# Group-norm and dynamic 3x3 convolution: f moved behind the first output unit, group sums a step ahead, VectorE takes every output unit

## The chip, the cores and the metric

The kernel runs on one core of one Trainium2 chip. The metric is the device time of one execution in microseconds. The kernel before takes 516.79 us, the median of three runs (516.51 to 518.01).

## The reference

For each of N = 32 images of 256 channels and 48x48 pixels, in float32:

```
xn   = group_norm(x, 32 groups, eps 1e-5)
f    = relu(Wc @ xn + bc)                         # 1x1, 256 -> 64 channels
gk1  = relu(Wc @ mean(xn) + bc)                   # 64 values
sk   = relu(Wc @ blockmax3x3(xn) + bc)            # 64 channels x 9 blocks of 16x16 pixels
dynW = relu(Wck[:,0]*(gk1*Wkk + bkk) + Wck[:,1]*sk + bck)   # a 64x64x3x3 kernel for this image
y    = conv3x3(f, dynW, pad 1) + b_ad
out  = x + Wf @ y + bf                            # 1x1, 64 -> 256 channels
```

The mean over xn is nearly zero and the maxima are taken from x itself; the normalisation is folded into the weights of the 1x1 product (`wcn_t`) and its bias (`f_bias`).

## The kernel before, in words

One image after the other flows through all five engines. An image lies in `X` in a ring of seven slots, as two halves t = 0, 1 of 128 channels each. Every engine's program is written out by hand; the waits are on counting semaphores. With i the number of the loop step, TensorE (PE) convolves image i, projects image i+1 and makes the output of image i-1. Its blocks are named here and in the prediction:

- **C0, C1, C2** (`conv_main`, line 1065): the three terms f_hi x dyn_hi, f_hi x dyn_lo, f_lo x dyn_hi of the convolution for 20 of the 24 rows of each half image, 36 matmuls each, float16, on four 64x64 tiles of the array, into banks 0 and 1. C0(i) needs `dyn_hi` and `f_hi` of image i and `y_main` of image i-1, C1 needs `dyn_lo`, C2 needs `f_lo`.
- **R** (`conv_rest`, line 1116): the remaining rows in the middle of the image, 108 matmuls of 192 columns, into banks 6 and 7, from `stack` and `upper`, which DMAs fill out of `f_hi` and `f_lo`.
- **F** (`project_f`, line 1142): f of image i+1, float32, 128 rows by 64 columns of the array (two tiles side by side), 24 instructions in three chunks, into banks 2 to 4. It needs `wcn_t`.
- **U0 to U5** (`unit`, line 1177): the output product, float32 on four 64x64 tiles, in six units of a half t and a piece of `Y`: two wide pieces of 2x480 pixels and a narrow one of 2x192. The table `OUT_UNITS` gives half, piece and first bank of each.
- **S** (`group_sums`, line 1289; for the first images `group_squares`, line 1270, and `group_means`, line 1259): group sums of the channels' means and squares, a few columns into bank 5.

VectorE (DVE) takes block maxima (lines 891 and 904), leaves the output units out of PSUM and adds them to `X` (`leave`, line 815), sums R into `Y` (926), and turns group sums into variance, inverse deviation and `wcn_t` (932 to 947). ScalarE (ACT) makes channel means (581) and squares (568), the root (633), `f_hi` and the full f (660, 666), copies the main part of y into `Y` (`y_main_out`, 558), makes `dyn_hi` and its full value (679, 681), and leaves one unit in six into `lone` (547), which GpSimd (POOL) then adds to `X` (472). For image 2 alone `y_main_out` is VectorE's. POOL also makes the dynamic weights (492 to 497), `dyn_lo` (519) and `f_lo` (507). SyncE (SP) issues all DMAs: loads five images ahead, stores one behind, and the copies into `stack`. The last two images have unit tables of their own.

Of the kernel before, what the change touches and what calls it, by code (L numbers as in the profile page):

```python
# [37 lines left out]
CHUNKS = 3  # L38
# [97 lines left out]
def build(nc, x, consts, out):  # L136
# [3 lines left out]
    with ctx:  # L140
# [156 lines left out]
        def units(n):  # L297

            return {N - 2: PENULT_UNITS, N - 1: LAST_UNITS}.get(n, OUT_UNITS)

        def aided(n):

            if n < UNAIDED or n == N - 3:
                return ()
            return {N - 2: PENULT_AIDED, N - 1: LAST_AIDED}.get(n, AIDED)

        def direct(n):

            order = ORDER if n < N - 2 else range(UNITS)
            return tuple(k for k in order if k not in aided(n))  # L310
# [26 lines left out]
        def unit_at(bank):  # L337

            return SHARED_AT if bank == SHARED else 0

        def unit_psum(piece, bank):
            at = unit_at(bank)
            return ps[:, bank:bank + 2, at:at + PIECES[piece][1]]
# [8 lines left out]
        def _(sp):  # L352
# [22 lines left out]
            def store_unit(n, k):  # L375
                t, piece, _ = units(n)[k]
# [63 lines left out]
        def _(pool):  # L440
# [28 lines left out]
            def add_to_x(n, k, t, piece, bank):  # L469
# [39 lines left out]

            def weights_low(n):  # L510
# [27 lines left out]
        def _(act):  # L538
# [4 lines left out]
            def leave(n, k, t, piece, bank):  # L543
                wait(act, added, evacuations(n, k) - 2)
                act.wait_ge(out_mm, count(n, k + 1, UNITS))
                act.wait_ge(bias_known, HALVES)
                nc.scalar.activation(unit_lone(n, k), unit_psum(piece, bank), ACT.Identity,
# [211 lines left out]
        def _(dve):  # L759
# [50 lines left out]
            def leave(n, k, t, piece, bank):  # L810
                dve.wait_ge(out_mm, count(n, k + 1, UNITS))
# [3 lines left out]
                nc.vector.scalar_tensor_tensor(out=out, in0=unit_psum(piece, bank), scalar=out_bias[:, t:t + 1],  # L815
# [566 lines left out]
```

## Time and profile before

| | us |
|---|---|
| median of three runs | 516.79 |
| profiled execution | 518.17 |
| its span | 516.5 |
| PE busy | 495.9 (96%) |
| ACT busy | 448.8 (87%) |
| DVE busy | 404.5 (78%) |
| POOL busy | 345.6 (67%) |
| on the chain that ended last | PE 91% |

The span is the profiled execution from the first to the last instruction, 1.7 us less than its time. PE's granted clock is full from 40 us on. The first steps of the loop, up to 88.6 us, are unlike the rest: the pipeline fills there, and the tables differ. From there to the last two images the step repeats itself.

### The profile page before, as it was taken

How to read it: one execution, taken by the hardware profiler on the slowest of the kernel's cores; microseconds unless marked ns; L12 is line 12 of the kernel's file. 1: busy time of each engine (PE TensorE's matmuls, PEld its weight loads, DVE VectorE, ACT ScalarE, POOL GpSimd, SP SyncE). 2: the span in 40 equal slices, each digit the busy share in tenths (PEclk: the TensorE clock that was granted, in tenths of full speed). 3: DMA queues.
4: the chain of work that ended last, by engine and by line, in shares of the span. 5: the costliest groups of instructions: out<-in, count | busy, mean ns of one | idle time of the engine just before them, and what ended most of it. 6: DMA issues, size and time to landing. Idle time of an engine off the chain costs nothing.

```text
span 516.5 us, 18046 instructions
## 1 busy us (share of the span) xinstructions
PE 495.9 (96%) x7690; PEld 289.5 (56%) x7690; DVE 404.5 (78%) x654; ACT 448.8 (87%) x512; POOL 345.6 (67%) x231
## 2 busy tenths in 40 slices
PE   4898999999999999999999999999999999999993
PEld 2354656555665555566655555665555566555571
DVE  6779898788787878878888887787888778787554
ACT  5679999999999999999999999999999999997321
POOL 5133775676676767667676776777677667776743
PEclk9789999999999999999999999999999999999997
DMA  8955577998888889987988998888899988555477
GB/s 339 419 206 198 211 295 296 355 369 333 321 309 311 305 341 368 345 322 293 331 320 318 362 361 297 311 329 302 318 371 347 336 312 328 203 198 198 193 285 277
DMA packets 48863, 157.92 MB, mean 306 GB/s; under 512 B 4752, under 2 KB 15888, under 8 KB 48784
## 3 DMA queue, kind: packets, MB, share of 16 engines
q1 hardware_dynamic: 48784, 156.78, 80.1%
q8 instruction: 61, 1.00, 0.8%
q14 instruction: 18, 0.15, 0.1%
HBM read 75.94 MB, written 75.50 MB: 293 GB/s over the span
## 4 chain that ended last, share of the span: by engine, by line
PE 91%; DVE 3%; DMA 2%; ACT 2%; issue 1%; POOL 1%; DVEq 0%; SPq 0%
PE ps L1065 34%; PE ps L1142 25%; PE ps L1177 23%; PE ps L1116 7%; DMA stack<-f_lo 1%; PE ps L1078 1%; PE ps L1289 1%; DVE X L815 1%; DMA const<-consts 1%; DVE strips L871 1%; POOL f_lo L507 0%; ACT unused L568 0%; ACT f L666 0%; DVE feats L891 0%; ACT dyn_hi L687 0%
## 5 line engine op out<-in xcount | busy, mean ns | idle before, releaser
L815 DVE SCALAR_TENSOR_TENSOR X<-ps,out_bias,X 128x960 f32<-128x960 f32 (+1 forms) x162 | 157.1, 975 | 21.4 <-PE ps L1177 21.3
L1177 PE MATMUL ps<-Y,const 64*64 64x480 f32 (+1 forms) x1536 | 142.6, 487 | 0.6 <-DVE X L815 0.5
L1142 PE MATMUL ps<-X,wcn_t 128*64 128x384 f32 (+1 forms) x768 | 133.3, 497 | 0.8 <-DVE wcn_t L947 0.8
L568 ACT ACTIVATE unused<-X,neg_mean 128x2304 bf16<-128x2304 f32 x60 | 132.0, 2201 | 0.4 <-DVE neg_mean L958 0.4
L581 ACT ACTIVATE unused<-X 128x2304 bf16<-128x2304 f32 x60 | 126.6, 2110 | 0.0
L891 DVE TENSOR_REDUCE feats<-X 128x6 f32<-128x1536 f32 x64 | 109.3, 1744 | 0.0
L472 POOL TENSOR_TENSOR X<-X,lone 128x960 f32<-128x960 f32 x30 | 67.1, 2238 | 49.0 <-DVE wcn_t L947 41.8
L1142 PEld LDWEIGHTS ps<-X,wcn_t 128*64 128x64 f32 x768 | 52.9, 138 | 72.2 <-issue 68.9
L507 POOL TENSOR_TENSOR f_lo<-f,f_hi 128x1152 f16<-128x1152 f32 x32 | 71.2, 2224 | 22.1 <-ACT f L666 22.1
L1177 PEld LDWEIGHTS ps<-Y,const 64*64 64x64 f32 x1536 | 61.1, 133 | 21.1 <-DVE Y L926 11.1
L1065 PE MATMUL ps<-f_hi,dyn_hi 64*64 64x480 f16 x1152 | 68.5, 372 | 3.7 <-ACT dyn_hi L687 2.7
L519 POOL TENSOR_TENSOR dyn_lo<-dyn_b,dyn_hi 128x576 f16<-128x576 f32 x32 | 41.1, 1285 | 40.3 <-ACT dyn_hi L679 40.1
L1065 PE MATMUL ps<-f_hi,dyn_lo 64*64 64x480 f16 x1152 | 67.0, 368 | 0.1
L1065 PE MATMUL ps<-f_lo,dyn_hi 64*64 64x480 f16 x1152 | 67.0, 372 | 0.0
L1065 PEld LDWEIGHTS ps<-f_hi,dyn_hi 64*64 64x64 f16 x1152 | 48.7, 107 | 26.8 <-issue 13.6
L492 POOL TENSOR_TENSOR dyn_a<-const,pool_g 128x576 f32<-128x576 f32 x30 | 34.9, 1164 | 42.9 <-DVE pool_g L839 42.9
L904 DVE TENSOR_REDUCE feats<-X 128x3 f32<-128x768 f32 x64 | 60.2, 941 | 0.0
L1065 PEld LDWEIGHTS ps<-f_hi,dyn_lo 64*64 64x64 f16 x1152 | 45.9, 107 | 24.4 <-issue 13.3
L1065 PEld LDWEIGHTS ps<-f_lo,dyn_hi 64*64 64x64 f16 x1152 | 33.8, 107 | 35.9 <-issue 17.2
L660 ACT ACTIVATE f_hi<-ps,f_bias 128x1152 f16<-128x1152 f32 x32 | 38.5, 1204 | 9.1 <-PE ps L1142 8.2
L497 POOL TENSOR_TENSOR dyn_a<-dyn_a,const 128x576 f32<-128x576 f32 x30 | 42.7, 1423 | 2.4
L1116 PE MATMUL ps<-stack,dyn_hi 64*64 64x192 f16 x1152 | 43.7, 245 | 0.3 <-DMA stack<-f_lo 0.3
(99 smaller groups left out, 558.8 us busy)
## 6 DMA issues: line engine op xcount, KB each, us to landing
X<-x SPq DMA_DIRECT2D x63, 1152.0 KB, 7.8
out<-X SPq DMA_DIRECT2D x61, 1152.0 KB, 7.3
out<-X SPq DMA_DIRECT2D x6, 480.0 KB, 3.5
stack<-f_hi SPq DMA_DIRECT2D x64, 32.5 KB, 2.3
stack<-f_lo SPq DMA_DIRECT2D x64, 32.5 KB, 4.4
X<-x SPq DMA_DIRECT2D x2, 576.0 KB, 7.1
upper<-f_hi SPq DMA_DIRECT2D x32, 32.5 KB, 2.6
out<-X SPq DMA_DIRECT2D x3, 192.0 KB, 2.1
```

The source lines that it names most:

```text
L472: nc.gpsimd.tensor_tensor(out, out, unit_lone(n, k), ALU.add).then_inc(added, 1)
L497: nc.gpsimd.tensor_tensor(dyn_a[:], dyn_a[:], b0, ALU.add).then_inc(dyn_step, 1)
L507: nc.gpsimd.tensor_tensor(f_lo[inner], f32[:], f_hi[inner], ALU.subtract) \
L568: nc.scalar.activation(unused[:, t], pixels(u, t), ACT.Square, scale=1.0 / SIDE, bias=neg_mean[:, n % 2, 1:2], accum_out=feats[:, (n + 1) ...
L581: nc.scalar.activation(unused[:, t], pixels(u, t), ACT.Identity, scale=1.0 / PIX, accum_out=feats[:, n % 2, t, MEAN:MEAN + 1]).then_inc(me ...
L815: nc.vector.scalar_tensor_tensor(out=out, in0=unit_psum(piece, bank), scalar=out_bias[:, t:t + 1], in1=out, op0=ALU.add, op1=ALU.add).then ...
L891: nc.vector.tensor_reduce(feats[:, n % 2, t, 0:4 * K].rearrange("p (k l) -> p k l", k=2)[:, :, 0:K], X[:, at:at + 2 * pitch].rearrange("p ...
L904: nc.vector.tensor_reduce(feats[:, n % 2, t, K:2 * K], X[:, at:at + 2 * pitch].rearrange("p (k f) -> p k f", k=2)[:, :, 0:rows] .rearrange ...
L1065: mm = nc.tensor.matmul(ps[CM * h:CM * (h + 1), CONV_BANKS[q], 0:MAIN], w[lanes, n % 2, tap, :], f[lanes, n % 2, r:r + MAIN_ROWS, LEFT - 1 ...
L1116: mm = nc.tensor.matmul(ps[CM * h:CM * (h + 1), rest_bank(n) + q, 0:REST], w[lanes, n % 2, taps[h], :], f[lanes, n % 2, r:r + REST_ROWS, L ...
L1142: mm = nc.tensor.matmul(ps[CM * h:CM * (h + 1), F_BANK + c, 0:width], wcn_t[:, n % 2, t, :], X[:, at:at + width], start=(t == 0), stop=(t ...
L1177: mm = nc.tensor.matmul(ps[rows, bank + q, col:col + width], wft[lanes, t, rows], Y[lanes, n % 2, at:at + width], start=True, stop=True)
```

## The change

OUT_UNITS is reordered and each unit has a column in its bank now, so two narrow units share bank 6. Images 0 to 2 have a table `FIRST_UNITS`. `TURN = 3` parts the loop: for i up to 3 PE runs C0, sums, C1, U0, F, U1, C2, U4, U5, U2, R, U3; from i = 4 on C0, U0, F, U1, C1, U4, U5, U2, C2, R, S, U3, with S for image i+2 where it was for i+1. No unit of images before the last two goes through ACT and POOL any more. From image 5 on `wcn_t` is made by POOL (`projection`). ACT takes `y_main` of image 2 and, from i = 3 on, makes the second channel mean and `dyn_hi` before `y_main`. POOL makes `f_lo` before `dyn_lo`. SP stores the two halves of an image at different places and loads them so. F keeps its two tiles.

The tables:

```diff
-OUT_UNITS = ((0, 0, 6), (0, 1, 2), (0, 2, 2), (1, 0, SHARED), (1, 2, 6), (1, 1, 2))
-AIDED = (3,)
-
-ORDER = (1, 0, 2, 3, 4, 5)
...
+OUT_UNITS = ((0, 0, 6, 0), (0, 1, 6, 0), (1, 0, SHARED, SHARED_AT), (1, 1, 2, 0),
+             (0, 2, 6, 0), (1, 2, 6, REST))
+
+FIRST_UNITS = OUT_UNITS[:4] + ((0, 2, 2, 0), (1, 2, 2, REST))
+
+ORDER = (0, 1, 4, 5, 2, 3)
+
+TURN = 3
```

SP's loop and POOL's:

```diff
             for i in range(N):
-                stack_rows(f_hi, 0, i + 1)
-                if i + AHEAD < N:
-                    load(i + AHEAD, 0)
-                    load(i + AHEAD, 1)
-                if i == N - 2:
-                    store(i - 1, 0)
-                    store(i - 1, 1)
-                stack_rows(f_lo, 1, i + 1)
-                if 0 < i < N - 2:
-                    store(i - 1, 0)
-                    store(i - 1, 1)
+                if i < N - 1:
+                    if inside(i - 2):
+                        store(i - 2, 1)
+                    if i + AHEAD < N:
+                        load(i + AHEAD, 0)
+                    stack_rows(f_hi, 0, i + 1)
+                    if i + AHEAD < N:
+                        load(i + AHEAD, 1)
+                    if inside(i - 1):
+                        store(i - 1, 0)
+                    stack_rows(f_lo, 1, i + 1)
+            store(N - 3, 1)
...
+            def projection(n):
+
+                if TURN + 1 < n < N:
+                    pool.wait_ge(norm_step, count(n, 3, NORM_STEPS))
+                    wait(pool, f_mm, n, -CHUNKS, CHUNKS)
+                    nc.gpsimd.tensor_scalar(wcn_t[:, n % 2], wct[:], norm[:, n % 2, 2:3], norm[:, n % 2, 4:5],
+                                            ALU.mult, ALU.mult).then_inc(wcn_ready, 1)
...
             for i in range(1, N):
-                add_x(3, i - 2)
                 weight_sums(i + 1)
+                f_low(i + 1)
                 weights_low(i + 1)
-                f_low(i + 1)
+                projection(i + 2)
```

ACT:

```diff
             f_out(3)
+            y_main_out(2)
             weights_high(3)
...
             for i in range(EARLY, N):
-                deviation(i + 1)
+                if i <= TURN:
+                    deviation(i + 1)
                 features(i + 1)
                 square_sum(0, i + 2)
                 square_sum(1, i + 2)
                 channel_mean(0, i + 3)
                 f_out(i + 1)
-                if i == N - 1:
-                    unit(3, i - 1)
-                y_main_out(i)
-                weights_high(i + 1)
-                if i < N - 1:
-                    unit(3, i - 1)
-                channel_mean(1, i + 3)
...
+                else:
+                    channel_mean(1, i + 3)
+                    weights_high(i + 1)
+                    if i == N - 1:
+                        unit(3, i - 1)
+                    y_main_out(i)
+                    deviation(i + 2)
```

DVE, the steady loop:

```diff
+            for i in range(TURN + 1, N - 1):
+                unit(3, i - 2)
+                middle_maxima(0, i + 2)
+                unit(0, i - 1)
+                outer_maxima(0, i + 2)
+                gains(i + 1)
+                middle_maxima(1, i + 2)
+                unit(1, i - 1)
+                outer_maxima(1, i + 2)
+                unit(4, i - 1)
+                unit(5, i - 1)
+                unit(2, i - 1)
+                variance(i + 2)
+                negate_mean(i + 3)
+                y_rest_out(i)
+                normalise(i + 2)
+            unit(3, N - 3)
```

PE's loop:

```diff
             for i in range(1, N - 1):
                 conv_main(0, i)
-                unit(0, i - 1)
-                if i >= EARLY:
-                    group_sums(i + 1)
-                unit(1, i - 1)
-                if i < EARLY:
-                    group_squares(i + 1)
-                conv_main(1, i)
-                project_f(i + 1)
-                if i < EARLY:
-                    group_means(i + 2)
-                conv_main(2, i)
+                if i <= TURN:
+                    if i < EARLY:
+                        group_squares(i + 1)
+                    else:
+                        group_sums(i + 1)
+                    conv_main(1, i)
+                    unit(0, i - 1)
+                    project_chunks(i + 1)
+                    if i < EARLY:
+                        group_means(i + 2)
+                    unit(1, i - 1)
+                    conv_main(2, i)
+                    unit(4, i - 1)
+                    unit(5, i - 1)
+                    unit(2, i - 1)
```

On PE, a step of the steady part before, from C0 to C2 (`dyn_hi` with `f_hi` is C0, with `f_lo` C2; `ps<-X` is F, `ps<-feats` S, `ps<-Y` a unit of four):

```order
L1065 MATMUL ps<-f_hi,dyn_hi 64x480 x36
L1177 MATMUL ps<-Y,const 64x480 x4
L1289 MATMUL ps<-feats,const 64x4 x2
L1177 MATMUL ps<-Y,const 64x480 x4
L1065 MATMUL ps<-f_hi,dyn_lo 64x480 x36
L1142 MATMUL ps<-X,wcn_t 64x395 x4
L1142 MATMUL ps<-X,wcn_t 64x384 x8
L1065 MATMUL ps<-f_lo,dyn_hi 64x480 x36
```

The same engine and stretch of the changed kernel (its own line numbers), with the S that now stands ahead of it, behind R:

```order
L1328 MATMUL ps<-feats,const 64x4 x2
L1216 MATMUL ps<-Y,const 64x480 x4
L1108 MATMUL ps<-f_hi,dyn_hi 64x480 x36
L1216 MATMUL ps<-Y,const 64x480 x4
L1182 MATMUL ps<-X,wcn_t 64x395 x4
L1182 MATMUL ps<-X,wcn_t 64x384 x8
L1216 MATMUL ps<-Y,const 64x480 x4
L1108 MATMUL ps<-f_hi,dyn_lo 64x480 x36
L1216 MATMUL ps<-Y,const 64x192 x8
L1216 MATMUL ps<-Y,const 64x480 x4
L1108 MATMUL ps<-f_lo,dyn_hi 64x480 x36
```

F moved from behind C1 to behind the first unit, between two units; three units now stand between C1 and C2, and S left the space between the units for the one after R.

On PE, step i = 2 of the filling pipeline before, from C0 to C2:

```order
L1065 MATMUL ps<-f_hi,dyn_hi 64x480 x36
L1177 MATMUL ps<-Y,const 64x480 x8
L1270 MATMUL ps<-feats,const 64x2 x2
L1065 MATMUL ps<-f_hi,dyn_lo 64x480 x36
L1142 MATMUL ps<-X,wcn_t 64x395 x4
L1142 MATMUL ps<-X,wcn_t 64x384 x8
L1259 MATMUL ps<-feats,const 64x2 x2
L1065 MATMUL ps<-f_lo,dyn_hi 64x480 x36
```

The same step of the changed kernel:

```order
L1108 MATMUL ps<-f_hi,dyn_hi 64x480 x36
L1309 MATMUL ps<-feats,const 64x2 x2
L1108 MATMUL ps<-f_hi,dyn_lo 64x480 x36
L1216 MATMUL ps<-Y,const 64x480 x4
L1182 MATMUL ps<-X,wcn_t 64x395 x4
L1182 MATMUL ps<-X,wcn_t 64x384 x8
L1296 MATMUL ps<-feats,const 64x2 x2
L1216 MATMUL ps<-Y,const 64x480 x4
L1108 MATMUL ps<-f_lo,dyn_hi 64x480 x36
```

The group squares stand directly behind C0 now, with no unit between; one unit moved behind C1 and one behind F.

On ACT, step i = 3 before, from `f_hi` of image 4 to the next root:

```order
L660 ACTIVATE f_hi<-ps,f_bias 128x24x48
L666 ACTIVATE f<-ps,f_bias 128x1152
L558 ACTIVATE Y<-ps 128x960
L679 ACTIVATE dyn_hi<-dyn_a 128x576
L681 ACTIVATE dyn_b<-dyn_a 128x576
L547 ACTIVATE lone<-ps,out_bias 128x960
L581 ACTIVATE unused,feats<-X 128x2304
L633 ACTIVATE norm<-norm 128x1
```

The same of the changed kernel:

```order
L677 ACTIVATE f_hi<-ps,f_bias 128x24x48
L683 ACTIVATE f<-ps,f_bias 128x1152
L598 ACTIVATE unused,feats<-X 128x2304
L696 ACTIVATE dyn_hi<-dyn_a 128x576
L698 ACTIVATE dyn_b<-dyn_a 128x576
L575 ACTIVATE Y<-ps 128x960
L650 ACTIVATE norm<-norm 128x1
```

The write of `lone` is gone, and the copy of y (line 575) moved behind the channel mean and the two weight instructions.

## Rows read from the trace of the kernel before

**Rows 1.** Busy time by stretch: length, then PE, PEld, DVE, ACT, POOL, clock, DMA
```profile
57.51:73.65 16.14, 15.58 (x247) 9.80 (x243) 14.16 (x22) 15.25 (x18) 11.32 (x9) 1.00 0.84 309
73.65:88.57 14.92, 14.92 (x243) 8.39 (x239) 12.62 (x21) 13.89 (x17) 7.92 (x7) 1.00 0.82 324
88.57:478.13 389.56, 389.56 (x6192) 227.84 (x6188) 314.08 (x495) 368.66 (x415) 281.52 (x183) 1.00 0.84 316
```

**Rows 2.** Timeline of PE, one steady step: start, duration, engine, line, what
```profile
253.39 2.10 PE L1065 MATMUL ps<-f_hi,dyn_hi 64*64 64x480 f16 x36
255.26 1.04 PE L1177 MATMUL ps<-Y,const 64*64 64x480 f32 x8
256.07 0.29 PE L1289 MATMUL ps<-feats,const 64*64 64x4 f32 x4
256.18 1.04 PE L1177 MATMUL ps<-Y,const 64*64 64x480 f32 x8
257.01 2.08 PE L1065 MATMUL ps<-f_hi,dyn_lo 64*64 64x480 f16 x36
259.02 4.13 PE L1142 MATMUL ps<-X,wcn_t 128*64 128x395 f32 x24
263.08 2.07 PE L1065 MATMUL ps<-f_lo,dyn_hi 64*64 64x480 f16 x36
...
264.98 0.25 PE L1116 MATMUL ps<-stack,dyn_hi 64*64 64x192 f16 x1
...
266.17 2.43 PE L1177 MATMUL ps<-Y,const 64*64 64x192 f32 x30
```

**Rows 3.** Timeline of PE, steps 1 to 3 of the loop
```profile
48.04 4.13 PE L1142 MATMUL ps<-X,wcn_t 128*64 128x395 f32 x24 [0.78 <-DVE wcn_t L947]
...
60.99 0.20 PE L1270 MATMUL ps<-feats,const 64*64 64x2 f32 x1
...
63.11 4.13 PE L1142 MATMUL ps<-X,wcn_t 128*64 128x395 f32 x24
...
76.32 0.17 PE L1289 MATMUL ps<-feats,const 64*64 64x4 f32 x2
```

**Rows 4.** Timeline of ACT and DVE, step 3 of the loop
```profile
76.63 0.22 DVE L932 TENSOR_SCALAR norm<-ps 128x1 f32<-128x1 f32 x1 [0.26 <-PE ps L1289]
...
77.22 2.20 ACT L568 ACTIVATE unused<-X,neg_mean 128x2304 bf16<-128x2304 f32 x1
...
81.62 2.11 ACT L581 ACTIVATE unused<-X 128x2304 bf16<-128x2304 f32 x1
...
83.72 1.20 ACT L660 ACTIVATE f_hi<-ps,f_bias 128x1152 f16<-128x1152 f32 x1
...
85.93 0.96 ACT L558 ACTIVATE Y<-ps 128x960 f32<-128x960 f32 x1
86.82 0.68 ACT L679 ACTIVATE dyn_hi<-dyn_a 128x576 f16<-128x576 f32 x1
87.41 0.67 ACT L681 ACTIVATE dyn_b<-dyn_a 128x576 f32<-128x576 f32 x1
87.98 1.04 ACT L547 ACTIVATE lone<-ps,out_bias 128x960 f32<-128x960 f32 x1
```

**Rows 5.** Timeline of PE, group means between two chunks of image 1's F
```profile
33.31 1.51 PE L1142 MATMUL ps<-X,wcn_t 128*64 128x384 f32 x8
34.75 0.28 PE L1259 MATMUL ps<-feats,const 64*64 64x2 f32 x4
34.96 2.80 PE L1142 MATMUL ps<-X,wcn_t 128*64 128x384 f32 x16
```

**Rows 6.** Groups of instructions by form: busy us, mean ns, idle before, releaser
```profile
L815 DVE SCALAR_TENSOR_TENSOR X<-ps,out_bias,X 128x960 f32<-128x960 f32 x98 | 118.6, 1213 | 6.9 <-PE ps L1177 6.8
L454 POOL TENSOR_SCALAR const<-const,bnd 128x64 f32<-128x64 f32 x1 | 0.4, 442 | 0.1
L1116 PE MATMUL ps<-stack,dyn_hi 64*64 64x192 f16 x1152 | 43.7, 245 | 0.3 <-DMA stack<-f_lo 0.3
```

More of the change, by code:

```diff
@@ L297, in units, with order, made @@
         def units(n):
+            if n < TURN:
+                return FIRST_UNITS
             return {N - 2: PENULT_UNITS, N - 1: LAST_UNITS}.get(n, OUT_UNITS)
         def aided(n):
-            if n < UNAIDED or n == N - 3:
-                return ()
-            return {N - 2: PENULT_AIDED, N - 1: LAST_AIDED}.get(n, AIDED)
+            return {N - 2: PENULT_AIDED, N - 1: LAST_AIDED}.get(n, ())
+        def order(n):
+            return range(UNITS) if n >= N - 2 else ORDER
+        def made(n, k):
+            if n < N - 2 and k == 4:
+                k = 5
+            return count(n, order(n).index(k) + 1, UNITS)
         def direct(n):
-            order = ORDER if n < N - 2 else range(UNITS)
-            return tuple(k for k in order if k not in aided(n))
+            return tuple(k for k in order(n) if k not in aided(n))
         def results(n, k):
@@ L335, in unit_out, with unit_psum @@
             return X[:, at:at + 2 * pitch].rearrange("p (b f) -> p b f", b=2)[:, :, 0:width]
[L337 to L342, printed above, removed]
+        def unit_psum(piece, bank, at):
             return ps[:, bank:bank + 2, at:at + PIECES[piece][1]]
@@ L375, in store_unit @@
             def store_unit(n, k):
-                t, piece, _ = units(n)[k]
+                t, piece, _, _ = units(n)[k]
                 _, width, _ = PIECES[piece]
@@ L467, in output_weights, with add_to_x @@
                     .then_inc(out_weights, 1)
-            def add_to_x(n, k, t, piece, bank):
+            def add_to_x(n, k, t, piece, bank, col):
                 out = unit_out(n % RING, t, piece)
@@ L808, in weight_bounds, with leave @@
                 nc.vector.reciprocal(bnd[:, 13:14], bnd[:, 12:13]).then_inc(bounds_ready, 1)
-            def leave(n, k, t, piece, bank):
-                dve.wait_ge(out_mm, count(n, k + 1, UNITS))
+            def leave(n, k, t, piece, bank, col):
+                dve.wait_ge(out_mm, made(n, k))
                 if n == 0:
@@ L814, in leave @@
                 out = unit_out(n % RING, t, piece)
-                nc.vector.scalar_tensor_tensor(out=out, in0=unit_psum(piece, bank), scalar=out_bias[:, t:t + 1],
+                nc.vector.scalar_tensor_tensor(out=out, in0=unit_psum(piece, bank, col), scalar=out_bias[:, t:t + 1],
                                                in1=out, op0=ALU.add, op1=ALU.add).then_inc(result, 1)
@@ L995, in _ @@
             outer_maxima(1, 2)
-            for i in range(1, N - 1):
+            for i in range(1, TURN + 1):
+                if i < EARLY:
+                    unit(3, i - 2)
                 if i > 1:
                     middle_maxima(1, i + 1)
+                if i > 1:
                     variance(i + 1)
@@ L1145, in project_chunk, with project_chunks @@
                 mm.then_inc(f_mm, 1)
-            def project_f(n):
-                if inside(n):
-                    begin_f(n)
-                    for c in reversed(range(CHUNKS)):
-                        project_chunk(n, c)
+            def project_chunks(n):
+                begin_f(n)
+                for c in reversed(range(CHUNKS)):
+                    project_chunk(n, c)
             def project_early(n, between):
@@ L1170, in project_features, with product @@
                 mm.then_inc(feats_mm, 1)
-            def product(n, k, t, piece, bank):
+            def product(n, k, t, piece, bank, col):
                 at, width, _ = PIECES[piece]
-                col = unit_at(bank)
                 for q, h in ((0, 0), (1, 1), (0, 1), (1, 0)):
@@ L1268, in group_squares @@
                 wait(pe, var_ready, n)
+                if inside(n - 3):
+                    wait_left(pe, n - 3, 2)
                 for lanes in (slice(0, CM), slice(CM, P)):
```

106 lines of the change are left out of this document (59 added, 47 removed).

## The prediction, on record before the changed kernel ran

> **What bounds the kernel now.** I read the page's shares first: PE is busy for 96% of the span and holds 91% of the chain. The busy time by stretch says where the rest is. From the fourth step to the last but one (88.57 to 478.13 us, 26 steps) PE is busy for 389.56 of 389.56 us: 14.98 us a step, with no idle time at all [rows 1]. ACT is busy for 368.66 us of it (95%), DVE for 314.08 (81%), POOL for 281.52 (72%). So nothing that this change takes from ACT, POOL or DVE can shorten a steady step; only PE's own blocks can, and what PE does is the same number of matmuls. The step can become shorter or longer by what lies between blocks, and longer by a new wait. The first steps are loose: step 2 is 16.14 us with 15.58 busy [rows 1]. Therefore I work out three things: the hand-overs between PE's blocks, the slack of the new order, and the filling of the pipeline.
>
> **The blocks of a steady step.** From the starts in [rows 2]: C0 1.87 us; a wide unit 0.81; S with the unit behind it 0.94 (256.07 to 257.01); C1 2.01; F 4.06; C2 1.90; R and the four units to the next C0 (253.39 + 14.98 = 268.37) 3.39, of which I give R 1.11, a wide unit 0.81, a narrow one 0.33. C0, C1 and C2 are 36 equal matmuls; C0 and C2 take 1.87 and 1.90, C1, which stands before F, takes 2.01: leaving the 64x64 tiles for F's 128x64 costs 0.14. F itself is 12 pairs; in [rows 5] the four pairs of image 1's first chunk take 1.44 us up to the group means, the eight behind them no more than 2.80: a pair is about 0.325 when it follows another, so F would be 3.90 and holds 0.16 of its own, at its start and end.
>
> **F between two float32 units.** The last pass of U0 is 0.40 us long where C1's was 0.21, and its four tiles start up to 0.07 apart, so I take 0.16 for leaving U0, not 0.14. Behind F, U1 loads float32 weights afresh; C2 did so with float16 at 0.03, I take 0.05. [rows 5] is the nearest measurement of float32 beside float32 across the two tilings: the four pairs before the group means take 1.44 where 4 x 0.325 is 1.30, so 0.14 for leaving F, and the means take 0.21 where S costs 0.13 in steady state (0.94 - 0.81). Nothing in the rows makes a switch between two float32 blocks cheaper than one between float16 and float32. The new step is C0 1.87 + U0 0.97 + F 4.06 + U1 0.86 + C1 1.88 + (U4, U5, U2) 1.47 + C2 1.88 + R 1.11 + (S, U3) 0.93 = 15.03 us, 0.05 more than 14.98. Over steps 4 to 30, 27 of them, that is **+1.3 us**. Bounds: with 0.10 for leaving U0 and nothing for U1 it is -0.06 a step, -1.6 us; with 0.25 for leaving U0 it is +0.14, +3.8 us. I take 0.05, since C1's row is the nearest.
>
> The Trainium skill ("TensorEngine Tiling", Key Properties) states that a change of the tiling mode, not of the tile alone, drains the array. The rows agree: 0.14 us in front of F and 0.14 in front of the means. By that rule alone the move is neutral, two switches a step before and two after, and the sum would be 1.3 us lower.
>
> **Whether a steady step gets a wait.** I lay the new order on offsets from C0's start: U0 1.87, F 2.84, F's end 6.90, U1 to 7.76, C1 to 9.64, U4 and U5 to 10.30, U2 to 11.11, C2 to 12.99, R to 14.10, S and U3 to 15.03. A hand-over from PE to another engine I take as 0.25 us, an estimate from [rows 4] (idle 0.26 before DVE's variance). Then: C0 needs `y_main`: 12.99 + 0.25 + 0.95 = 14.2, slack 0.8. U4 writes the banks of U1: 7.76 + 0.25 + 1.21 [rows 6] = 9.2, slack 0.4, the smallest. F needs the last unit out of bank 2: behind S DVE has eight small instructions of about 0.2 us like the variance of [rows 4] until about 0.8 of the next step, then that unit, 1.21: about 2.1 against 2.84, slack 0.7. U2 needs f evacuated: 6.9 + 0.25 + 2.21 = 9.4 against 10.30. POOL's product (442 ns for half the columns [rows 6], so 0.4 to 0.9 us, I take 0.6) follows the norm at 0.8: 1.4 against 2.84. `dyn_lo` and `f_lo` come a step early: POOL's order is free. What I cost at nothing here is hidden under PE; if a cover were gone the price is the shortfall times 27. ACT loses the 0.94 us of the lone unit a step (87.98 [rows 4] to the next mean), DVE gains 1.1 of 14.98. SP's new order blocks a load behind a store's landing and `stack` behind that load, but the data are used two steps later. So **0 us** in steady state.
>
> **The first steps.** Here the new order costs. The squares of image i+1 come from ACT late, and before, PE did two units in front of the sums that need them; now the sums stand directly behind C0, and everything on PE queues behind them.
> - *Step 1.* F(2) starts at 48.04, on `wcn_t` [rows 3], and DVE's way to it is unchanged, so this start stays. Before, C0(2) followed at 57.51. Now U1 comes too: 0.81 more, C0(2) at 58.3, done at 60.2.
> - *Step 2.* C2(1) ends at 48.04 + 4.06 + 0.1 (means) + 0.86 + 1.9 = 54.95. ACT: 0.25, y 0.89, `dyn_hi` 0.6 (steps in [rows 4]), two squares 4.40 + 0.1 = 61.2. So the sums come at 61.3 (60.99 before [rows 3]) with 1.1 us of idle PE ahead. Then sums 0.1, C1 1.9, U0 0.97: F(3) at 64.3 against 63.11 [rows 3]. F, means, U1, C2, 0.66, 0.81, R, U3 are 10.3: C0(3) at 74.6 against 73.65.
> - *Step 3.* `y_main` of image 2 is ACT's now. C2(2) ends at 71.2; ACT: 0.25 + 0.89 + 0.6 + 4.5, so S(4) at 77.5 against 76.32 [rows 3], again 1.1 us idle. From S on ACT is the longer way: 0.90 to the squares (76.32 to 77.22), 6.50 to `f_hi` (83.72), 2.21 for f, 2.10 for the mean that now stands ahead (81.62 to 83.72), 1.16 for the weights (86.82 to 87.98), 0.95 for y [rows 3, 4]: 77.5 + 13.8 = 91.3. PE alone would be there at 77.5 + 13.3 = 90.8. C0(4) waits for `y_main` of image 3 and starts at 91.35 against 88.57.
>
> That is **+2.8 us**, kept to the end, since the steady steps have no idle time in which to win it back. Bounds: if ACT were early in both steps, PE's moved unit alone (0.81) and the extra S (0.1), 0.9; if the waits of steps 2 and 3 were 0.3 longer each and F(5) then waited for unit 3, 3.6. I take 2.8: every piece of it has a row.
>
> **The end.** The last step has no S (-0.1). R of the last image waited 0.3 us for `stack` [rows 6]; `f_lo` is now made ahead of `dyn_lo` and its copy is issued ahead of the store, so this goes: **-0.4 us** together (0 to -0.5). The last two images are as before.
>
> **Sum.** 2.8 + 1.3 - 0.4 = +3.7 us on the profiled execution's 518.17 (span 516.5 and 1.7 around it): 521.9. That execution is 1.4 above the median of the runs, 516.79; against the median the forecast is **520.5 us**.
>
> **Rivals.**
> - *A, faster: a switch between two float32 blocks is hidden.* If the weights of F and of U1 loaded under the neighbour and nothing drained, the step would lose 0.16, 0.05 and the 0.16 inside F: 14.66, and 27 x -0.32 + 2.4 = -6.2 us, 510.6 us. It decides from a hand-over sum 0.09 a step below mine. For it: the weight loads of steady units do run under the matmuls. Against it: [rows 5], and the skill's rule above. Chance 0.08.
> - *B, no change: the first steps absorb themselves.* If ACT reaches the squares earlier than I lay it, the start costs 0.9 and the hand-overs come out at nothing: 0.9 - 0.4 = +0.5, 517.3 us. For it: step 2 had 0.56 us of idle PE [rows 1], which I already use. Chance 0.15.
> - *C, much slower: a steady wait.* U4 waits for DVE's unit 1 when DVE is more than 0.4 us late, as it would be if its maxima ran in front of it at the wrong moment; 0.2 us over the slack costs 5.4 us: 526 us. For it: DVE has 1.1 us more to do and the slack is the smallest. Against it: by my offsets DVE stands idle before that unit. Chance 0.12.
> - *The forecast.* Chance 0.65, own range 518.5 to 522.5.
>
> **The numbers.** A measurement of this kernel tells from about 0.3% (1.6 us), so faster is below 515.2 and slower above 518.3. Faster: A and a sliver of B, 0.10. Same: most of B and the low edge of the forecast, 0.14. Slower: the rest, 0.76. The range 517.2 to 522.9 leaves out A, most of C and little of the forecast.
>
> **What would show it.** PE idle again before the group squares of step 2 and before S of step 3, about 1.1 us each, released by ACT's squares; C0(4) at about 91.3, released by y; a steady step of 15.03 us with PE never idle; 0.16 us more than a plain unit between U0 and F; R of the last image without a wait for `stack`. I am wrong if the steady step is below 14.95, if PE idles in it, or if C0(4) starts before 90.

## The result and the profile after

| | before | changed |
|---|---|---|
| median of the runs | 516.81 us (6 runs, 515.8 to 518.11) | 522.45 us (6 runs, 521.02 to 522.61) |
| ratio | 1 | 1.0104, interval 1.009 to 1.0118 |
| profiled execution, its span | 518.17, 516.5 | 522.53, 520.7 |

The changed kernel is slower by 5.6 us, where 3.7 were forecast; 522.45 lies inside the range. Measured once more, on another occasion:

> The changed kernel once more, unedited. Is the step of 16.24 us (step 19, PE idle 0.92 us in the midst of C0 with no releaser) part of the order, then it comes back at the same step; is it a chance of this execution, it is gone or elsewhere. The start of C0(1), 39.49 us here and 40.59 in the kernel before, should lie anywhere between such values in both kernels, since the code up to it is the same. From C0(1) to C0(4) I expect 52.2 us again.

521.85 us (4 runs) against 517.15 (11 runs), ratio 1.0095 (1.0077 to 1.0113). The medians are 4.7 us apart there, 5.6 the first time. Both profiled executions have the same first steps: 52.16 us from C0(1) to C0(4) in each.

Busy time by stretch in the changed kernel, cut at the starts of C0(2), C0(3), C0(4) and C0(30) (columns as in [rows 1]):

```profile
58.77:74.80 16.03, 15.31 (x246) 10.45 (x242) 13.21 (x22) 14.89 (x17) 10.22 (x8) 1.00 0.85 305
74.80:91.65 16.85, 15.71 (x247) 9.35 (x240) 13.77 (x23) 16.06 (x19) 10.55 (x8) 1.00 0.88 303
91.65:483.17 391.52, 390.60 (x6189) 226.94 (x6192) 327.48 (x497) 349.39 (x388) 234.23 (x183) 1.00 0.90 313
```

Beside [rows 1]: step 2 is 0.1 us shorter and step 3 is 1.9 us longer. In the long stretch ACT fell from 368.66 to 349.39 us and POOL from 281.52 to 234.23, and it grew by 1.96 us all the same. Of PE's 0.92 us without work there, all stands at one place, in step 19:

```profile
319.40 0.81 PE L1108 MATMUL ps<-f_hi,dyn_hi 64*64 64x480 f16 x11 [0.92 <-issue]
```

"Issue" means that no semaphore held it. The second execution has this step at 15.01 us and a gap of 0.37 us in step 10. So its place is a matter of chance. Whether the new order brings more such gaps is left open further down.

One steady step on PE, to set beside [rows 2] (start, duration, engine, line, what):

```profile
226.81 2.12 PE L1108 MATMUL ps<-f_hi,dyn_hi 64*64 64x480 f16 x36
228.69 1.05 PE L1216 MATMUL ps<-Y,const 64*64 64x480 f32 x8
229.67 4.13 PE L1182 MATMUL ps<-X,wcn_t 128*64 128x395 f32 x24
...
233.73 1.03 PE L1216 MATMUL ps<-Y,const 64*64 64x480 f32 x8
234.59 2.05 PE L1108 MATMUL ps<-f_hi,dyn_lo 64*64 64x480 f16 x36
236.47 1.63 PE L1216 MATMUL ps<-Y,const 64*64 64x192 f32 x24
237.92 2.05 PE L1108 MATMUL ps<-f_lo,dyn_hi 64*64 64x480 f16 x36
239.79 0.25 PE L1159 MATMUL ps<-stack,dyn_hi 64*64 64x192 f16 x1
```

Read the starts, since the durations overlap: C0 1.88, U0 0.98, F 4.06, U1 0.86, C1 1.88, U4 to U2 1.45, C2 1.87, R 1.11, then S and U3 0.92. No row has an idle time in brackets. The next C0 starts at 241.82, 15.01 us later. The prediction had 0.97, 4.06, 0.86, 1.88, 1.47, 1.88, 1.11 and 0.93.

PE in steps 1 to 3, to set beside [rows 3] (idle time before the row and its releaser in brackets):

```profile
43.69 0.28 PE L1309 MATMUL ps<-feats,const 64*64 64x2 f32 x4 [1.54 <-ACT unused L585]
44.10 2.79 PE L1108 MATMUL ps<-f_hi,dyn_lo 64*64 64x480 f16 x36
46.66 1.82 PE L1216 MATMUL ps<-Y,const 64*64 64x480 f32 x8
48.41 0.99 PE L1182 MATMUL ps<-X,wcn_t 128*64 128x395 f32 x4
...
61.63 0.22 PE L1309 MATMUL ps<-feats,const 64*64 64x2 f32 x2 [0.72 <-ACT unused L585]
...
64.55 0.88 PE L1182 MATMUL ps<-X,wcn_t 128*64 128x395 f32 x4
...
77.67 0.22 PE L1328 MATMUL ps<-feats,const 64*64 64x4 f32 x2 [0.72 <-ACT unused L585]
...
91.65 1.20 PE L1108 MATMUL ps<-f_hi,dyn_hi 64*64 64x480 f16 x17 [0.42 <-ACT Y L575]
```

Steps 2 and 3 are as the prediction drew them: PE waits for ACT's squares in front of the sums, and C0(4) is released by y of image 3, which comes last on ACT. Step 1 is not. PE idles 1.54 us in front of the squares, and behind them C1 takes 2.56 us (44.10 to 46.66) where it takes 1.9 elsewhere, and U0 1.75 where it takes 0.98. The windows show what changed there (length, PE, PEld, DVE, ACT, POOL, granted clock, DMA share, GB/s), in the changed kernel:

```profile
42.00:44.00 2.00, 0.43 (x8) 0.19 (x4) 1.32 (x2) 1.63 (x2) 2.00 (x2) 1.00 0.92 251
44.00:46.00 2.00, 1.90 (x32) 1.05 (x36) 1.95 (x3) 1.73 (x2) 0.04 (x1) 0.81 1.03 389
46.00:48.00 2.00, 2.00 (x20) 0.54 (x12) 1.63 (x4) 2.00 (x4) 0.00 (x0) 0.50 1.01 374
48.00:50.00 2.00, 2.00 (x14) 0.81 (x12) 1.22 (x1) 2.00 (x3) 0.00 (x0) 0.83 0.48 195
```

A window at 0.50 is TensorE at 1.2 GHz, half of its speed. Narrower windows put the fall between 45.2 and 45.4 us, over a microsecond after C1 had begun, and the return between 48.6 and 48.8. In the kernel before, the seven windows from 38 to 52 us all show 1.00.

ACT in step 3, to set beside [rows 4]: from the squares of the next image to y the same pieces, with both means now in front of y.

```profile
78.58 2.20 ACT L585 ACTIVATE unused<-X,neg_mean 128x2304 bf16<-128x2304 f32 x1
...
85.09 1.20 ACT L677 ACTIVATE f_hi<-ps,f_bias 128x1152 f16<-128x1152 f32 x1
...
87.30 2.11 ACT L598 ACTIVATE unused<-X 128x2304 bf16<-128x2304 f32 x1
...
89.40 0.68 ACT L696 ACTIVATE dyn_hi<-dyn_a 128x576 f16<-128x576 f32 x1
...
90.55 0.95 ACT L575 ACTIVATE Y<-ps 128x960 f32<-128x960 f32 x1
```

And three groups of instructions, to set beside [rows 6] (busy us, mean ns, idle before, releaser): the wide units are now 125 on VectorE, R waits for nothing, and the product on GpSimd takes 448 ns.

```profile
L838 DVE SCALAR_TENSOR_TENSOR X<-ps,out_bias,X 128x960 f32<-128x960 f32 x125 | 151.4, 1213 | 36.0 <-PE ps L1216 36.0
L1159 PE MATMUL ps<-stack,dyn_hi 64*64 64x192 f16 x1152 | 44.0, 244 | 0.0
L524 POOL TENSOR_SCALAR wcn_t<-const,norm 128x128 f32<-128x128 f32 x27 | 12.1, 448 | 20.0 <-DVE norm L961 20.0
```

### The profile page after: what moved, and what is told of

Same layout as the page of the kernel before. It is cut to its first block, busy times and chain, and to the rows that moved or that the text cites. A ratio compares the mean times of both kernels' runs of the same rounds, so it can differ in the third digit from the quotient of the medians.

```text
span 520.7 us, 17912 instructions
## 1 busy us (share of the span) xinstructions
PE 497.8 (96%) x7690; PEld 291.0 (56%) x7690; DVE 417.2 (80%) x653; ACT 431.3 (83%) x486; POOL 296.2 (57%) x231
## 4 chain that ended last, share of the span: by engine, by line
PE 80%; ACT 2%; DVE 0%; issue 0%; DVEq 0%; ACTq 0%
PE ps L1108 30%; PE ps L1216 23%; PE ps L1182 21%; PE ps L1159 6%; ACT unused L598 1%; DVE X L838 0%; ACT unused L585 0%; ACT f_hi L677 0%; DVEq L142 0%; ACT f L683 0%; ACT Y L575 0%; ACT dyn_hi L696 0%; ACT dyn_b L698 0%; PE ps L1328 0%; ACTq L119 0%
## 5 line engine op out<-in xcount | busy, mean ns | idle before, releaser
L838 DVE SCALAR_TENSOR_TENSOR X<-ps,out_bias,X 128x960 f32<-128x960 f32 (+1 forms) x189 | 185.3, 1009 | 41.0 <-PE ps L1216 41.0
L1216 PE MATMUL ps<-Y,const 64*64 64x480 f32 (+1 forms) x1536 | 154.5, 492 | 0.0
L914 DVE TENSOR_REDUCE feats<-X 128x6 f32<-128x1536 f32 x64 | 111.6, 1745 | 0.0
L1108 PE MATMUL ps<-f_hi,dyn_hi 64*64 64x480 f16 x1152 | 70.1, 374 | 4.7 <-ACT dyn_hi L704 2.4
L1216 PEld LDWEIGHTS ps<-Y,const 64*64 64x64 f32 x1536 | 59.7, 133 | 25.4 <-issue 18.5
L1108 PEld LDWEIGHTS ps<-f_hi,dyn_hi 64*64 64x64 f16 x1152 | 54.4, 107 | 22.3 <-issue 13.8
L1108 PEld LDWEIGHTS ps<-f_lo,dyn_hi 64*64 64x64 f16 x1152 | 38.7, 107 | 32.7 <-issue 15.9
L1108 PEld LDWEIGHTS ps<-f_hi,dyn_lo 64*64 64x64 f16 x1152 | 38.5, 107 | 31.5 <-issue 15.0
L1159 PEld LDWEIGHTS ps<-stack,dyn_hi 64*64 64x64 f16 x1152 | 40.8, 106 | 5.7 <-issue 1.3
L504 POOL TENSOR_TENSOR dyn_a<-dyn_a,dyn_b 128x576 f32<-128x576 f32 x30 | 42.5, 1417 | 2.4
```

Of the source, the lines that this page charges most:

```text
L504: nc.gpsimd.tensor_tensor(dyn_a[:], dyn_a[:], dyn_b[:], ALU.add).then_inc(dyn_step, 1)
L914: nc.vector.tensor_reduce(feats[:, n % 2, t, 0:4 * K].rearrange("p (k l) -> p k l", k=2)[:, :, 0:K], X[:, at:at + 2 * pitch].rearrange("p ...
L1108: mm = nc.tensor.matmul(ps[CM * h:CM * (h + 1), CONV_BANKS[q], 0:MAIN], w[lanes, n % 2, tap, :], f[lanes, n % 2, r:r + MAIN_ROWS, LEFT - 1 ...
L1159: mm = nc.tensor.matmul(ps[CM * h:CM * (h + 1), rest_bank(n) + q, 0:REST], w[lanes, n % 2, taps[h], :], f[lanes, n % 2, r:r + REST_ROWS, L ...
L1216: mm = nc.tensor.matmul(ps[rows, bank + q, col:col + width], wft[lanes, t, rows], Y[lanes, n % 2, at:at + width], start=True, stop=True)
```

## The experiments

All times are medians, and each ratio is to the kernel before, measured on the same occasion. Step lengths are distances between the starts of C0 in the profiled execution.

**Unit before the sums.** In steps 1 to 3 PE does U0 in front of the sums, as the kernel before did:

```diff
+                    unit(0, i - 1)
                     if i < EARLY:
                         group_squares(i + 1)
 ...
                     conv_main(1, i)
-                    unit(0, i - 1)
```

> In steps 1 to 3 the first unit goes back in front of the group sums. Theory (PE idles in front of the sums, and in step 1 that idle time also takes its clock to 1.2 GHz): F(2) starts on wcn_t again, 1.5 us earlier; step 2 is 0.9 us shorter since U0 lies in the wait; step 3 does not change, since from S(4) on ACT is the longer way. Together 2.4 us less, about 520.0 against 522.4. Rival (the sums' place is hidden; DVE's new order delays the first steps): within 0.3 us of the changed kernel.

520.11 us (6 runs), ratio 1.0066 (1.0046 to 1.0086); the changed kernel had 521.85 on this occasion, so 1.7 us went where 2.4 were expected. Step 1 is 17.70 us in place of 19.28, and the clock stays at 1.00. But step 2 gained only 0.15 us: F(3) came earlier, and then the narrow units ran into ACT, which had not yet taken f out of its banks:

```profile
70.77 0.55 PE L1216 MATMUL ps<-Y,const 64*64 64x192 f32 x7 [0.41 <-ACT f L683]
```

Step 3 gained 0.13, and C0(4) again waits for y, 0.47 us. So outside step 1 the rows fit ACT's chain as what sets these steps, wherever PE waits for it.

**Filler.** Seven matmuls of 480 columns into a free bank behind C0(1) fill the 1.54 us; nothing else changes:

```diff
                 if i <= TURN:
+                    if i == 1:
+                        filler(7)
                     if i < EARLY:
                         group_squares(i + 1)
```

> Only the idle time in front of the sums of step 1 is filled: seven matmuls of 480 columns into the free bank 6, whose result nobody reads, behind C0(1). Theory (the idle 1.5 us drops the clock, and C1, U0 and F's first chunk then run at 1.2 GHz): the granted clock stays at 2.4 GHz, C1(1) takes 1.9 us instead of 2.57, U0 1.0 instead of 1.75, F(2) starts 1.5 us earlier, and the whole is 1.5 us faster than the changed kernel. Rival (those blocks were slow for a wait or for the DMA traffic beside them): no change, or 0.1 us slower.

520.68 us (6 runs), ratio 1.0067 (1.0048 to 1.0086). Step 1 17.70 us, steps 2 and 3 16.03 and 16.84 as in the changed kernel. The median is 1.2 us below the 521.85 of the changed kernel, the step 1.58: the added work makes the program faster, since it keeps the clock up.

```profile
42.00:44.00 2.00, 1.85 (x24) 0.87 (x26) 1.31 (x3) 1.36 (x4) 1.19 (x1) 1.00 0.96 357
44.00:46.00 2.00, 2.00 (x36) 0.76 (x27) 1.89 (x6) 2.00 (x4) 0.00 (x0) 1.00 1.05 342
46.00:48.00 2.00, 2.00 (x16) 1.09 (x14) 2.00 (x3) 2.00 (x3) 0.00 (x0) 1.00 1.01 406
```

**One part alone: the squares directly behind C0 in step 1, in the kernel before.**

```diff
                 conv_main(0, i)
+                if i == 1:
+                    group_squares(i + 1)
                 unit(0, i - 1)
 ...
-                if i < EARLY:
+                if 1 < i < EARLY:
                     group_squares(i + 1)
```

> The kernel before with one piece of the change alone: in step 1 the group squares stand directly behind C0, in front of the units 0 and 1, on PE; everything else stays. Theory (the missed term): PE idles 1.54 us in front of them, the granted clock falls to 1.2 GHz for about 3.4 us afterwards, in which units 0 and 1 (1.71 us at full clock) and C1 (1.90) run, and F(2) starts 1.5 us later than by the blocks' full-clock times. PE is at F(2) 0.41 + 0.13 + 1.71 + 1.9 = 4.15 us behind the squares by full clock, 5.7 by the slow one, with the squares 4.19 us after C0(1): F(2) 9.8 to 9.9 us after C0(1) in place of 7.45, step 1 of 19.3 us in place of 16.92, and 2.4 us more in all (ratio 1.0045). Rival without a fall of the clock: F(2) 8.35 us after C0(1), step 1 of 17.8 us, 0.9 us more (1.0017).

516.71 us (12 runs), ratio 1.0001 (0.9987 to 1.0015): my theory failed here. Step 1 took 17.42 us, 0.50 more than before, and the clock did not fall, though PE idled just as long:

```profile
42.00:44.00 2.00, 1.14 (x16) 0.62 (x20) 1.31 (x3) 1.36 (x4) 1.22 (x1) 1.00 0.95 371
44.00:46.00 2.00, 2.00 (x39) 0.96 (x32) 1.89 (x6) 2.00 (x4) 0.00 (x0) 1.00 1.04 431
46.00:48.00 2.00, 2.00 (x25) 0.76 (x18) 2.00 (x3) 2.00 (x3) 0.00 (x0) 1.00 0.93 361
```

The idle time alone is not the cause. Two things differ behind it: here 16 float32 matmuls follow at once and C1's 0.4 us of waiting for GpSimd's `dyn_lo` is hidden under them; in the changed kernel C1 follows with that gap in front of it (squares at 43.69, C1 at 44.10). The gap alone is not the cause either: the kernel with the filler has it too (squares at 42.83, C1 at 43.24), as has the kernel before (44.78 and 45.19), and both kept their clock. The 0.4 us saved there is also why the step came out below the rival's 17.8.

**Squares, then the unit.** This tells the two apart inside the changed kernel: the same 1.54 us idle, but U0 between the squares and C1, in step 1 alone.

```diff
                         group_sums(i + 1)
+                    if i == 1:
+                        unit(0, i - 1)
                     conv_main(1, i)
-                    unit(0, i - 1)
+                    if i > 1:
+                        unit(0, i - 1)
```

> The changed kernel with U0 between the group squares and C1 in step 1 alone (steps 2 and 3 as in the changed kernel). PE idles the same 1.54 us in front of the squares; what differs is what it does in the first microsecond behind them: U0's 8 float32 matmuls, under which C1's 0.4 us of waiting for dyn_lo is hidden, in place of a gap and then C1. In the kernel before with its sums moved in front of its units in step 1 the clock stayed at full speed after the same idle time, against the theory as it stood then. Theory now: the clock falls only where the idle time is followed by more of it (the 0.4 us in front of C1); here it stays, F(2) waits for the weights and starts 7.45 us after C0(1), step 1 takes 17.7 us in place of 19.28, and the time is 1.6 us below the changed kernel's. Rival: in the changed kernel's program the idle time of 1.54 us alone makes the clock fall, and the other kernel escaped by chance: step 1 of 18.5 to 19.3 us with a granted clock of 0.5 behind the squares.

518.97 us (7 runs), ratio 1.0056 (1.0036 to 1.0076). Step 1 is 17.70 us, the clock 1.00 throughout, and PE's wait for the squares is still 1.5 us. The order of two blocks is worth 1.6 us of a step. This kernel has the lowest median of the changed family, though its interval overlaps those of the two edits above, and it is still slower than the kernel before. Behind the squares, this kernel and that with early squares have no gap and float32 matmuls, where the changed kernel has a gap and float16 ones. Which of the two differences counts is not separated.

**y of image 2 given back to VectorE.**

```diff
-            y_main_out(2)
             weights_high(3)
 ...
+                if i == 2:
+                    y_main_out(i)
                 y_rest_out(i)
```

> The changed kernel with y_main of image 2 given back to VectorE (in step 2, behind unit 2). Theory: ACT reaches the squares of image 4 0.89 us earlier, so the 0.72 us for which PE waits in front of S(4) in step 3 goes, C0(4) comes 0.7 us earlier, still behind a wait for y of image 3 of about 0.4 us, since the ACT chain from S(4) is unchanged; 0.7 us less than the changed kernel. Rival: VectorE, which now does y_main behind unit 2, gives y_rest, the normalisation and so F(4) later by 0.5 us or more, and the gain is 0.2 or nothing.

522.78 us (4 runs), ratio 1.0112 (1.0095 to 1.0129): no gain, the rival is nearer. Steps 2 and 3 are 17.32 and 15.82 us, 0.27 more in sum than in the changed kernel. PE's wait for ACT in front of S(4) went, but VectorE reached y late, behind the three narrow units (duration 1.14 from 75.91):

```profile
77.19 2.07 PE L1115 MATMUL ps<-f_hi,dyn_hi 64*64 64x480 f16 x36 [1.02 <-DVE Y L940]
```

C0(4) again waits 0.41 us for y of image 3, as the theory of ACT's chain says.

**A short mean in step 3.** The mean of the second half of image 6 is left out, in effect (64 pixels):

```diff
+                    some = 1 if (t, n) == (1, TURN + 3) else 2
+                    width = 64 if some == 1 else HPIX
```

> The changed kernel with one pass of ACT cut short: the mean of the second half of image 6, which in step 3 stands between f and y of image 3, reads 64 pixels in place of all (so this mean is left out, in effect). It takes about 0.3 us in place of 2.1. Theory: ACT's chain from S(4) to C0(4) loses 1.8 us, PE's own blocks are the longer way, and C0(4) stands at once behind them: 0.42 us earlier than in the changed kernel, with no wait. Rival: C0(4) waits for something beside y (dyn_hi or f), which would still hold it: less than 0.2 us.

521.21 us (one run). Step 3 is 16.26 us, 0.58 shorter, C0(4) without a wait: the mean was on the path. But step 4 is 15.41 in place of 14.95, since F(5) now waits for a bank:

```profile
91.01 2.07 PE L1111 MATMUL ps<-f_hi,dyn_hi 64*64 64x480 f16 x36
92.88 1.00 PE L1219 MATMUL ps<-Y,const 64*64 64x480 f32 x8
94.27 1.22 PE L1185 MATMUL ps<-X,wcn_t 128*64 128x395 f32 x6 [0.39 <-DVE X L841]
```

Of 0.58 us 0.12 remain. Two engines stand within half a microsecond of each other in this step, and taking one away shows the other.

**The price of a switch.** In each F of images 5 to 31 a small product on 64x64 tiles stands between two chunks: two switches of tiling and four matmuls more.

```diff
                 for c in reversed(range(CHUNKS)):
+                    if c == 1 and n > TURN + 1:
+                        small(n)
                     project_chunk(n, c)
```

> Two small float32 matmuls on 64x64 tiles stand between the first and the second chunk of F, for images 5 to 31, which is 27 times two switches of the tiling between float32 blocks and four instructions of their own; what they write is overwritten by F's last chunk. Theory (every switch drains the array, whatever the type): 0.14 for leaving F, 0.21 for the small ones, 0.05 at the second chunk's start, 0.3 to 0.4 us a step, 8 to 11 us in all, and the steady step goes from 15.01 to about 15.4. Rival (between float32 blocks a switch is hidden and only the instructions cost, 0.11 us as S does between units): 3 us in all, a step of 15.12.

531.06 us (4 runs), ratio 1.0271. Steady step 15.37 us in place of 15.01, 0.36 more: two switches do not hide between float32 blocks, which is what rival A needed. The Trainium skill ("TensorEngine Tiling (Array Packing)", Key Properties) says that a change of tiling mode drains the array. These rows agree in so far as the changes cost time between float32 blocks too:

```profile
233.72 1.55 PE L1188 MATMUL ps<-X,wcn_t 128*64 128x395 f32 x8
235.20 0.28 PE L1127 MATMUL ps<-Y,const 64*64 64x4 f32 x4
235.41 2.48 PE L1188 MATMUL ps<-X,wcn_t 128*64 128x384 f32 x14
```

The first chunk takes 1.48 us up to the small product where 4 pairs at 0.325 are 1.30, and the product itself 0.21: the same picture as [rows 5].

**How much slack VectorE has in front of U4** (rival C). In the changed kernel unit 1 starts after an idle time and is out at 236.06; U4 starts at 236.47:

```profile
234.84 1.22 DVE L838 SCALAR_TENSOR_TENSOR X<-ps,out_bias,X 128x960 f32<-128x960 f32 x1 [0.76 <-PE ps L1216]
```

Together that is 1.17 us of room. One more reduction in front of unit 1 in 26 steps, a large and a small one:

```diff
                 middle_maxima(1, i + 2)
+                if i + 2 < N:
+                    pad(i + 2)
                 unit(1, i - 1)
```

> The changed kernel with one reduction more on VectorE in each of the 26 steps 4 to 29, in front of unit 1: a copy of the outer maxima (1.745 us), written to a tile that nobody reads. Theory (rival C's mechanism): VectorE has 0.76 us of idle time in front of unit 1 and U4 another 0.41 us of slack, together 1.17 us; the 0.57 us over it come back in every step: step 15.58 us, +14.9 us in all. Rival: the slack is not 1.17 us but the whole idle time of VectorE in a step (2.3 us), since VectorE catches up before anything waits: step 15.01 and no change. Third: a step is bound elsewhere once VectorE is late, and the full 1.745 us less 0.76 comes back: step 16.0, +26 us.

533.98 us (4 runs), ratio 1.0329; steady step 15.51 us, 0.505 more.

> As the large addition, with the small reduction in its place: a copy of the middle maxima (0.945 us) on VectorE in front of unit 1, in steps 4 to 29. Theory: it fits into the 0.76 us of idle time in front of unit 1 and the 0.41 us of slack behind it (1.17 us together), so the steady step stays at 15.01 us and the time is that of the changed kernel. The large addition (1.745 us) cost 0.505 us a step, which puts the true slack at 1.24 us. Rival: a wait appears as soon as the slack in front of unit 1 is used up, since U4 is held by the unit's bank: 0.1 to 0.2 us a step, 3 to 5 us in all.

522.69 us (4 runs), ratio 1.0105 (1.0086 to 1.0124): steady step 15.01, no change. In the kernel with the large addition the idle time in front of unit 1 is gone (start, duration on VectorE), and PE waits in front of U4:

```profile
238.05 0.94 DVE L928 TENSOR_REDUCE feats<-X 128x3 f32<-128x768 f32 x1
238.91 1.74 DVE L937 TENSOR_REDUCE waste<-X 128x6 f32<-128x1536 f32 x1
240.57 1.21 DVE L839 SCALAR_TENSOR_TENSOR X<-ps,out_bias,X 128x960 f32<-128x960 f32 x1
```

```profile
239.50 2.06 PE L1120 MATMUL ps<-f_hi,dyn_lo 64*64 64x480 f16 x36
241.83 1.69 PE L1228 MATMUL ps<-Y,const 64*64 64x192 f32 x24 [0.27 <-DVE X L839]
```

The reduction costs 1.66 us from start to start (238.91 to 240.57), and 1.66 less 1.17 is 0.49. Two lessons on reading: sum starts, not durations; and the bracket says 0.27 where C1 to U4 grew by 0.45 (2.33 against 1.88), since the ends of matmuls are modelled in the profile and a short wait can be hidden in part.

**The weights' product given back to VectorE.**

```diff
-                if TURN + 1 < n < N:
+                if False:
 ...
-                    if n > TURN + 1:
-                        return
```

> The changed kernel with the steady product of the weights with the norm given back from GpSimd to VectorE (346 ns there, 448 ns on GpSimd), behind the norm's three small steps and in front of unit 3 of the image before. Theory: this part of the change is worth nothing, since F starts behind U0 at 2.86 us of the step and unit 3 is out of its bank at about 1.95; with 0.25 to 0.35 us more in front it is out at 2.3. Steady step 15.00 to 15.01 us, the time is that of the changed kernel. Rival: F waits for unit 3's bank, 0.1 us a step or more (2.7 us in all), so this part is needed by the new order.

521.29 us (4 runs), ratio 1.01 (1.0069 to 1.0132); steady step 15.01. In the steady steps this part of the change is worth nothing: nobody waits for VectorE there. In step 4 alone the wait that the rival named is there, and the step takes 15.22 us in place of 14.95:

```profile
94.25 1.22 PE L1180 MATMUL ps<-X,wcn_t 128*64 128x395 f32 x6 [0.20 <-DVE X L838]
```

**The end alone, in the kernel before.**

```diff
-                if i == N - 2:
-                    store(i - 1, 0)
-                    store(i - 1, 1)
                 stack_rows(f_lo, 1, i + 1)
-                if 0 < i < N - 2:
+                if 0 < i < N - 1:
 ...
-                weights_low(i + 1)
-                f_low(i + 1)
+                if i == N - 2:
+                    f_low(i + 1)
+                    weights_low(i + 1)
```

> The kernel before with the change's two edits on the last image alone: the copies of f_lo are issued ahead of the store on SP in step 30, and GpSimd makes f_lo ahead of dyn_lo there. Theory: the 0.3 us that R of the last image waits for stack goes, so the time from C0(31) to the end falls from 23.36 to 23.0 to 23.1 us and nothing else moves: ratio to before 0.999 to 1.0. The changed kernel has 22.66 to 22.69 there; the other 0.35 us would be its missing S and its order of step 30, which this kernel does not have. Rival: the whole 0.7 us of the changed kernel's shorter end is the wait for stack and what lies behind it: 22.7 us here.

516.98 us (12 runs), ratio 1.0004 (0.9991 to 1.0017): not to be told from before. R of the last image no longer waits:

```profile
499.79 0.55 PE L1178 MATMUL ps<-Y,const 64*64 64x192 f32 x8
500.12 0.26 PE L1117 MATMUL ps<-stack,dyn_hi 64*64 64x192 f16 x2
```

The narrow unit takes 0.33 us to the next block where the kernel before has 0.85 with its wait, and PE's last matmul ends 14.86 us after C0(31) where it was 15.36 (14.89 in the changed kernel). But the kernel before with early squares, whose end has no edit, does not wait for `stack` either, and has 15.04 there. So the edit gives between 0.18 and 0.50 us of PE's time: part of the wait in the kernel before was chance. From VectorE's last instruction to the end of the span there are 6.4 us here, 6.1 in both unedited ends, and 5.8 to 5.9 in all eleven profiled executions with the new order. From C0(31) to the end of the span it is 23.23 us here (23.0 to 23.1 were expected), 23.36 in the kernel before, 23.02 with early squares. So the gain of the end is not separated from chance.

## Why the prediction was right, and where its size was off

The bound was read rightly: PE's own blocks and the filling of the pipeline, and nothing that ACT, POOL or VectorE gave up came back as time (ACT 19 us and POOL 47 us less busy in the steady stretch, nothing gained). Along the prediction's steps, from C0(1) on, against [rows 1 to 4]:

| term | predicted | measured in the profiled execution |
|---|---|---|
| step 1, U1 moved in | +0.8 | +0.78 at full clock, +1.58 for the fall of the clock |
| step 2 | +0.15 | -0.11 |
| step 3, ACT's chain | +1.85 | +1.92 |
| steady steps | +1.3 | +0.6, and +1.2 by the chance gap |
| end | -0.4 | -0.7 (0.5 of it on PE); -0.3 against the unedited end of the kernel with early squares |

The last step of the loop without its S (-0.1) was counted to the end in the prediction and stands in the steady steps here. The measured terms add up to +5.3 us. The span grew by 4.2, because C0(1) stood at 39.49 us in place of 40.59; the profiled executions of the other kernels have it anywhere from 38.6 to 40.6 without an edit to what precedes it.

- *Step 1 is the mis-sized term.* "PE alone's" 0.8 us was right to 0.02 (17.70 with the filler, 16.92 before), and the path with it. What I left out was that PE, moved behind ACT's squares, would stand idle and then start with a gap, and that the granted clock would fall: +1.58 us. The step of the prediction that fails is "this start stays": F(2) begins 8.92 us after C0(1) (39.49 to 48.41) where it was 7.45. No row of the trace of before could show it, since full clock held there from 40 us; but the prediction had itself drawn idle time of 1.1 us in front of the sums of steps 2 and 3, never laid out the same wait in step 1, and priced none of them at the clock. The filler and the two kernels with U0 in front of C1 show the term by removing it; the kernel before with early squares shows that idle time alone does not bring it.
- *Luck in the sum.* Without the clock the measured terms come to 2.5 to 2.9 us, so 3.7 was 0.8 to 1.2 too much for what it counted. That it lies near the 4.1 to 4.5 us that the steps account for (below) is in part the missing term and the others' excess offsetting each other.
- *Steps 2 and 3.* I had 1.1 us of idle time in each and C0(3) and C0(4) 1.0 and 2.8 us later than before. Idle was 0.72 in each, and the steps came out 0.26 us below and 0.07 above the forecast. The chain from S(4) to C0(4) was 13.8 us by sums of [rows 3, 4] and is 13.98 (77.67 to 91.65). The short mean shows that it was this chain, and that VectorE's bank for F(5) stood 0.46 us behind.
- *Steady step.* 15.03 forecast, 15.006 measured. Leaving U0 for F costs 0.18 (0.984 against 0.806), predicted 0.16; the 0.03 too much lay in small roundings elsewhere. It is the same number of switches as before; the one into F is a little dearer.
- *Rivals.* A is refuted: the steady step did not become shorter, and the added switches cost 0.36 us a step. B failed: the start absorbed nothing. C had its mechanism right: VectorE has 1.17 us in front of U4, 0.945 us more fits, 1.745 comes back at 0.5 a step. The slack read from offsets, 0.4 us behind unit 1, was 0.41 in the trace.

Of the measured 5.6 us between medians, 1.6 is the clock (three kernels), about 0.8 the block in step 1, 1.9 ACT's chain, 0.6 steady hand-overs, less 0.1 in step 2 and 0.3 to 0.7 at the end. The sum is 4.1 to 4.5. The rest is 1.1 to 1.5 of the 5.6, but 0.2 to 0.6 of the 4.7 of the second occasion: it is open, and much of it may be scatter. Gaps like the one in step 19 may be part of it: four of the eleven profiled executions with the new order have one or two of them, and none of the three with the order of before. That is too few to call it an effect, and no run was made to separate it.

## What to carry to other kernels

Where one engine is busy all the time, moving work off the others bought nothing here; price the change by the hand-overs between that engine's blocks and by the steps in which the pipeline fills, where every block moved behind a late producer shifts all that follows. When a change lets TensorE wait, lay out what it does right behind the wait: here the order of two blocks decided whether 1.6 us were lost to the clock, and useless work was cheaper than none. A freed wait is worth only the distance to the next engine (0.58 us freed, 0.12 kept).

## What the runs showed of the hardware

- The granted clock fell from 2.4 to 1.2 GHz after 1.54 us of idle time, four tiny matmuls, a further gap of 0.4 us and 0.8 to 1.3 us of C1. This is so in each of the eight profiled executions with that order of blocks (step 1 of 19.28 to 19.32 us). After the same idle time with float32 matmuls following at once it stayed, in both kernels that had that order. Of each one execution was profiled; for the kernel before with early squares the median of 12 runs, at ratio 1.0001, also speaks against the 2.4 us that a fall was expected to cost.
- PE sometimes stops with nothing to wait for ("issue": 0.3 to 1.4 us in the bracket, 0.6 to 1.6 on the step), at a step that differs from one execution to the next: step 19 once, step 10 in two others (+0.6, +1.6), and steps 9 and 15 in one (+0.7, +0.6). One such gap is as large as the effects measured here, so a single profile doesn't give a step's cost; its commonest value over the steps does.
- A change of tiling between float32 blocks is not hidden: leaving U0 for F cost 0.18 us where leaving C1, float16, cost 0.14, and two changes with four small matmuls cost 0.36.
